# Latent attention on one core: the next batch's preparation moved to other slots of VectorE and GpSimd, and its last latent transposes to another PSUM bank

**Profiler page.** One profiled execution on the slowest core, in us unless ns is written; L12 is line 12 of the kernel. 1 busy time (PEld: TensorE's weight loads), 2 busy tenths in 40 slices (PEclk: granted clock), 3 DMA queues, 4 the chain that ended last, 5 costly groups with the idle time before them and its releaser, 6 DMA issues. The chain is left out here.

```text
span 3608.2 us, 89141 instructions
## 1 busy us (share of the span) xinstructions
PE 3313.0 (92%) x34218; PEld 2701.3 (75%) x34218; DVE 2425.1 (67%) x7923; ACT 1959.2 (54%) x4767; POOL 817.1 (23%) x827
## 2 busy tenths in 40 slices
PE   6888896999999999999999868888979999999999
PEld 5676774888888888888888756766757777777787
DVE  4665654778777777777777535565656767777764
ACT  2444453666666666666666524454545555555553
POOL 2322221222222222222222222222210111111100
PEclk8998997999999999999999978898989999999999
DMA  5000000000000000000000040000000000000000
GB/s 223 1 1 1 1 1 18 14 20 20 20 20 20 20 20 20 20 20 20 20 20 20 8 151 1 1 1 1 1 1 1 1 1 1 1 1 7 4 7 10
DMA packets 51336, 66.83 MB, mean 19 GB/s; under 512 B 4962, under 2 KB 40290, under 8 KB 49378
## 3 DMA queue, kind: packets, MB, share of 16 engines
q1 hardware_dynamic: 50914, 61.13, 5.3%
HBM read 58.56 MB, written 2.56 MB: 17 GB/s over the span
## 5 line engine op out<-in xcount | busy, mean ns | idle before, releaser
L1286 DVE SCALAR_TENSOR_TENSOR d_acc<-d_raw,d_taps,d_acc 128x255 f32<-128x255 f32 (+2 forms) x1152 | 642.9, 599 | 146.2 <-ACT d_raw L1276 132.6
L2355 ACT ACTIVATE s_probs<-s_probs,s_nmax 128x128 f32<-128x128 f32 (+1 forms) x768 | 280.7, 443 | 187.9 <-DVE s_nmax L186 187.3
L1511 ACT COPY d_power<-bank 128x768 f32<-128x768 f32 x320 | 259.0, 809 | 218.7 <-PE bank L1504 218.7
L702 POOL TENSOR_TENSOR a_q<-a_rope 64x512 f32<-64x512 f32 x128 | 164.0, 1281 | 738.7 <-DVE a_rope L692 384.7
L186 DVE CUSTOM_DVE_ANT_0 a_area<-bank,mask 128x128 f32<-128x128 f32 (+1 forms) x512 | 160.3, 355 | 241.8 <-PE bank L720 239.4
L739 ACT ACTIVATE a_area<-a_area,a_nmax 128x128 f32<-128x128 f32 (+1 forms) x512 | 226.6, 444 | 165.2 <-DVE a_nmax L186 164.1
L1274 ACT ACTIVATE d_acc<-bank,d_tap_bias,d_taps 128x256 f32<-128x256 f32 x384 | 196.0, 561 | 166.5 <-PE bank L1255 158.7
L186 DVE CUSTOM_DVE_ANT_0 s_probs<-bank,mask 128x128 f32<-128x128 f32 (+1 forms) x768 | 220.9, 353 | 61.7 <-PE bank L2336 60.6
L765 ACT COPY a_area<-bank 128x512 f32<-128x512 f32 (+1 forms) x260 | 140.1, 578 | 138.7 <-PE bank L756 138.1
L2377 DVE COPY s_probsT<-bank 128x384 f32<-128x384 f32 x192 | 106.0, 555 | 119.9 <-PE bank L2363 117.7
L692 DVE TENSOR_TENSOR a_rope<-bank,a_sinT 32x512 f32<-32x512 f32 x256 | 177.4, 693 | 5.6
(11 more groups left out here) (267 smaller groups left out, 8783.3 us busy)
## 6 DMA issues: line engine op xcount, KB each, us to landing
d_alpha<-d_alpha_rows SPq DMA_DIRECT2D x64, 256.0 KB, 3.5
d_g_decay<-d_running_rows SPq DMA_DIRECT2D x32, 258.0 KB, 3.4
a_w_o<-in_a_w_o SPq DMA_DIRECT2D x2, 2048.0 KB, 16.5
a_area<-in_a_q_nope SPq DMA_DIRECT2D x2, 1536.0 KB, 8.2
x<-in_x SPq DMA_DIRECT2D x8, 256.0 KB, 16.3
d_wk<-in_d_wk SPq DMA_DIRECT2D x1, 2048.0 KB
d_wq<-in_d_wq SPq DMA_DIRECT2D x1, 2048.0 KB
d_wv<-in_d_wv SPq DMA_DIRECT2D x1, 2048.0 KB
```

The costliest lines, as they stand in the source:

```text
L702: nc.gpsimd.tensor_tensor(q[CL:P, n % 2], rope1[CL:P], rope2[CL:P], ALU.add)\
L1286: last = nc.vector.scalar_tensor_tensor(out=acc[:, r % 3, j, d:T], in0=raw[:, r % 2, j, 0:T - d], scalar=taps[:, r // 2, h, 3 - d:4 - d], ...
L1511: nc.scalar.copy(power[:], b_step[:, :, 0:3 * P]).then_inc(g.step_out, 1)
L2355: last = nc.scalar.activation(own, own, ACT.Exp, scale=-1.0, bias=nmax[:, s % 2, t, i:i + 1])
```

**Starting point.**

| | before |
|---|---|
| median of three runs | 3618.64 us (3610.35 to 3619.7) |
| the profiled execution | 3609.97 us, span 3608.2 us |
| PE busy | 3313.0 us (92%) |
| DVE busy | 2425.1 us (67%) |
| ACT busy | 1959.2 us (54%) |
| POOL busy | 817.1 us (23%) |
| mean granted TensorE clock | 0.957 of full speed |

**Task.**

```python
xn    = layernorm(x)                                  # (8, 256, 256)
q     = rmsnorm(xn @ q_a) @ q_b                       # 192 latents -> 16 heads x (128 nope + 64 rope)
ckv, k_pe = split(xn @ kv_a, [64, 64])                # 64 latents, one shared rope key
k_nope, v = split(rmsnorm(ckv) @ kv_b, [128, 128])    # per head
query = concat(q_nope, rope(q_pe)); key = concat(k_nope, rope(k_pe))
probs = softmax(causal(query @ key.T * 192 ** -0.5))
x     = x + (probs @ v).reshape(8, 256, 2048) @ o_w
# ternary feed-forward of layer 0, interleaved batch by batch:
x     = x + layernorm(x) @ w_ternary + bias
```

**Patch.**

- VectorE: the normalization of x (p = 1, and for the ternary feed-forward p = 6) stands behind the slot's masked maxima instead of behind the rope products. The mean-square step of p = 4 stands ahead of that slot's rope products. The latents' normalization is cut in two: token tile 0 at the end of slot 4, tile 1 (with the copy of the values) in slot 5, ahead of its rope products. The reciprocal of the softmax sums now comes ahead of the layer-norm statistics.
- GpSimd: at p = 4 the latent step (rope of the shared key, RMS factors) stands ahead of the addition of the slot's rope products instead of behind it.
- TensorE and ScalarE: the last 64 rows of the latents q are transposed into the second half of bank `b_o`, which attention does not use, instead of into `b_prep`, so that these transposes do not wait for ScalarE's copy.

No arithmetic is added or taken away.

```diff
@@ -385,6 +385,7 @@
         b_prep, b_q, b_s, b_pT, b_o, b_y = (core.bank[0], core.bank[1], core.bank[3:5],
                                             [core.bank[5], core.bank[2]], core.bank[6],
                                             core.bank[7])
+        b_qT1 = b_o[0:QL1, T:2 * T]
         PAIRS_ALL = NB * PAIRS
 
 
@@ -560,11 +561,12 @@
             nc.vector.tensor_scalar(ms_eps[:], ms[:], 1e-6, None, ALU.add)\
                 .then_inc(g.ms_eps_ready.sem, 1)
 
-        def prep_norm_dve(dve, it):
-            dve.wait_ge(*g.rms_ready(it, 1))
-            dve.wait_ge(*g.latT_in_psum(it, 0))
-            dve.wait_ge(*g.v_ready(it, 0))
-            for t in range(NT):
+        def prep_norm_dve(dve, it, tiles):
+            for t in tiles:
+                if t == 0:
+                    dve.wait_ge(*g.rms_ready(it, 1))
+                    dve.wait_ge(*g.latT_in_psum(it, 0))
+                    dve.wait_ge(*g.v_ready(it, 0))
                 nc.vector.scalar_tensor_tensor(
                     out=q_tok[:, t], in0=lat[:, t, 0:QL], scalar=inv_rms[:, t, 0:1],
                     in1=norm_w[:, 0:QL], op0=ALU.mult, op1=ALU.mult).then_inc(g.norm_ready.sem, 1)
@@ -639,14 +641,14 @@
             pe.wait_ge(*g.norm_ready(it, 2 * NT))
             pe.wait_ge(*g.kpe_ready(it, 1))
             pe.wait_ge(*g.lat_ready(it, NT))
+            pe.wait_ge(*g.latT_ready(it, 0))
             for t in range(NT):
                 nc.tensor.transpose(b_prep[:, t * P:(t + 1) * P], q_tok[:, t, 0:P], core.ident[:])
                 last = nc.tensor.transpose(b_prep[:, T + t * P:T + (t + 1) * P], k_tok[:, t],
                                            core.ident[:])
             last.then_inc(g.latT_in_psum.sem, 1)
-            pe.wait_ge(*g.latT_ready(it, 1))
             for t in range(NT):
-                last = nc.tensor.transpose(b_prep[0:QL1, t * P:(t + 1) * P], q_tok[:, t, P:QL],
+                last = nc.tensor.transpose(b_qT1[:, t * P:(t + 1) * P], q_tok[:, t, P:QL],
                                            core.ident[:])
             last.then_inc(g.latT_in_psum.sem, 1)
 
@@ -657,7 +659,7 @@
             nc.scalar.copy(latT[:, half].rearrange("p a t -> p (a t)"), b_prep[:, :])\
                 .then_inc(g.latT_ready.sem, 1)
             act.wait_ge(*g.latT_in_psum(it, 2))
-            nc.scalar.copy(qT1[0:QL1, half], b_prep[0:QL1, 0:T]).then_inc(g.latT_ready.sem, 1)
+            nc.scalar.copy(qT1[0:QL1, half], b_qT1).then_inc(g.latT_ready.sem, 1)
 
         def prep_late_dve(dve, it):
             dve.wait_ge(*g.norm_ready(it, 2 * NT))
@@ -910,7 +912,7 @@
                 if after_attention:
                     ternary_row_sum_dve(dve)
                 prep_rms_dve(dve, -1)
-                prep_norm_dve(dve, -1)
+                prep_norm_dve(dve, -1, range(NT))
                 prep_late_dve(dve, -1)
                 if after_attention:
                     ternary_weight_dve(dve)
@@ -927,28 +929,30 @@
                     if n < PAIRS_ALL:
                         max_dve(dve, n, 0)
                         max_dve(dve, n, 1)
+                    if it + 1 < NB and p == 1:
+                        ln_normalize_dve(core, dve, mla_at(it + 1), it + 1)
+                    if ternary_in(it) is not None and p == 6:
+                        ln_normalize_dve(core, dve, ternary_at(ternary_in(it)), ternary_in(it))
                     if n > 1:
                         oT_dve(dve, n - 2)
+                    if it + 1 < NB:
+                        if p == 4:
+                            prep_rms_dve(dve, it)
+                        if p == 5:
+                            prep_norm_dve(dve, it, [1])
+                            prep_late_dve(dve, it)
                     if n + 2 < PAIRS_ALL:
                         rope_dve(dve, n + 2)
+                    if n < PAIRS_ALL:
+                        recip_dve(dve, n)
                     if it + 1 < NB:
                         if p == 0:
                             mla_stats_dve(dve, it + 1)
-                        if p == 1:
-                            ln_normalize_dve(core, dve, mla_at(it + 1), it + 1)
                         if p == 4:
-                            prep_rms_dve(dve, it)
-                        if p == 5:
-                            prep_late_dve(dve, it)
-                    if n < PAIRS_ALL:
-                        recip_dve(dve, n)
-                    if it + 1 < NB and p == 4:
-                        prep_norm_dve(dve, it)
+                            prep_norm_dve(dve, it, [0])
                     if ternary_in(it) is not None:
                         if p == 5:
                             ternary_stats_dve(dve, ternary_in(it))
-                        if p == 6:
-                            ln_normalize_dve(core, dve, ternary_at(ternary_in(it)), ternary_in(it))
                         if p == 7:
                             ternary_add_dve(dve, ternary_in(it))
                     if n > 1 and p == 1:
@@ -1013,14 +1017,14 @@
                 for n in range(PAIRS_ALL):
                     it, p = n // PAIRS, n % PAIRS
                     pool.wait_ge(*g.q_rope_ready(0, min(n + 2, PAIRS_ALL)))
+                    if it + 1 < NB and p == 4:
+                        prep_latent_pool(pool, it)
+                        pool.wait_ge(*g.rms_ready(it, 1))
                     if n + 2 < PAIRS_ALL:
                         rope_pool(pool, n + 2)
                         pool.wait_ge(*g.q_rope_ready(0, n + 3))
-                    if it + 1 < NB:
-                        if p == 0:
-                            ln_rstd_pool(core, pool, mla_at(it + 1))
-                        if p == 4:
-                            prep_latent_pool(pool, it)
+                    if it + 1 < NB and p == 0:
+                        ln_rstd_pool(core, pool, mla_at(it + 1))
                     if ternary_in(it) is not None:
                         if p == 5:
                             ln_rstd_pool(core, pool, ternary_at(ternary_in(it)))
```

**Predicted.** TensorE sets the latent attention's pace, stopping only for late preparation. In the first attention 63 us of waits and 24 us of clock go, 170 us in both; less 20 us of new waits, 150 us: 3469 us, range 3430 to 3520.

**Effect.** Run time went down by 5.6%.

The changed kernel takes 3414.01 us (median of four runs, 3412.92 to 3415.71) against 3618.28 us before: the ratio is 0.944, with a 95% interval of 0.9424 to 0.9456. That is 204 us less; the range of the prediction had its lower end at 3430 us. The two profiled executions, by whose rows the rest goes, differ by 195.1 us of span (3608.2 to 3413.1 us).

The account below looks back on a forecast made before the run.

Parts of the forecast that it names:

- The forecast of a faster kernel: Whole kernel: the change makes it faster, chance 0.94, against 0.03 for the same and 0.03 for slower.
- What bounds the kernel: Latent attention: TensorE sets the pace and stops only where the next batch's preparation is late.
- The waits: First latent attention: TensorE waits for normalized x (39.3 us), attention output (29.2 us), bank copy (4.7 us); some 63 us go.
- a wait of 6.2 us for one at the start: First attention's waits for normalized x: about 6 of the 39.3 us belong to the start and stay.
- The clock: First latent attention, behind each late normalization: TensorE loses 1.7 us at the lower clock level, 14 times, so 24 us.
- The new waits: Latent attention: normalization ahead of the attention output on VectorE holds TensorE up 1.5 us in each of 14 batches, 20 us.
- The case of a slower kernel: VectorE's earlier steps wait for GpSimd inputs, two or three times a batch for 4 us each: about 3640 us, chance 0.03.

**Why the prediction was right in its direction and missed the time.**

The prediction said: TensorE sets the pace of the latent attention; it waits there for the normalized x, for the attention output that VectorE makes behind a late normalization of the latents, and for a copy that frees a bank; the change takes these waits away, some 63 us in each of the two attentions, and 24 us of lower clock with them; new waits give back 20 us; 150 us remain, 3469 us, at least 3430. The forecast of a faster kernel held; the time was missed. The kernel took 3414.01 us, 204 us less than the 3618.28 us before it (ratio 0.944, interval 0.9424 to 0.9456).

**What bounds the kernel: right.** In the changed kernel TensorE is busy 52.16 of the 52.58 us of a batch, at full clock. The waits that earlier work on VectorE and GpSimd took away, 113.3 us, are TensorE's whole loss of idle time.

**The waits: right in place, and nearly in size.** The three waits of TensorE that were named, for the normalized x, for the attention output and for the copy that frees a bank, fell from 87.8, 58.5 and 10.8 us to 31.7, 12.1 and 0 us, 113.3 us together, or some 117 us without the new waits below, where the prediction had some 124 us; the whole fall of TensorE's idle time is 113.6 us. Almost all that is left of the first lies outside the repeated batches, 11.8 us of it at the first transpose of the program. The prediction took a wait of 6.2 us for one at the start; it stands behind the first attention, at 580 us, with one of 3.67 us ahead of it, and both stayed. Moving the latents' step alone back (the latents' RMS factors and normalization, on VectorE and GpSimd) cost 75.8 us, moving x's normalization alone back 80.7 us. Putting back GpSimd's order alone cost 59 us, in one run: before, GpSimd did its 1.27 us rope addition ahead of the latents' step, so that the RMS factors came when VectorE had been idle 3.81 us.

**The clock: the step that failed.** The prediction gave the lower clock level 1.7 us behind each late transpose of x, some 46 us in both attentions, and put it at nothing behind the other waits. TensorE's busy time for the same 34218 matmuls fell by 81.5 us. Behind the transposes of x the term was about right: in eleven batches TensorE had been busy 32.9 us longer there than in the changed kernel, some 42 us for 14 batches (an estimate, 32.9 x 14 / 11). What was left out is the stretch at p = 5, behind the wait for the attention output: 31.6 us in the same eleven batches, some 40 us for 14. The term was read from one batch of 64.57 us, and there this stretch ran at full clock (8.55 us busy, 8.27 us in the changed kernel). In nine of the eleven it did not: in the neighbouring batch, of 68.37 us, it took 12.37 us at a granted clock of 0.71, and the median of the latents' transposes was 421 ns before and 273 ns after.

The price of the clock is also a joint one, which a price for each wait cannot give. With x's normalization alone put back, the lower clock followed about one of its two waits in a batch. With the latents' step alone put back, slow matmuls lasted 3.6 us behind its 3.75 us wait. With the bank put back as well, which adds a wait of 0.68 us that ends about 5 us later, they lasted 9.7 us, and the kernel took 3538.82 us, 38 us more than the two parts' own costs (75.8 and 11.1 us) add to the changed kernel's 3414.01 us. The new bank, which the prediction priced at its waits of 0.7 us, was worth 51 us beside all the other waits (3567.84 us with x's normalization and the latents' step put back, against 3619.16 us for the kernel before on the same chip), and 11 us without them. Between these last two kernels the lower clock differs mainly behind the transposes of x at p = 6: 230.0 us of busy time in eleven batches with the old bank, 216.8 us with the new one.

The Trainium skill, in "TensorE: Matmul & The Clock Gate", section "What's actually happening", describes TensorE's clock as gated between 1.2 and 2.4 GHz by its own recent activity. The trace agrees: the same two score matmuls take 1.06 us in some stretches behind a wait and 0.60 us else, and the granted clock of a batch goes from 1.00 to 0.97 when x's normalization is put back and two waits of 2.1 us with it.

**The new waits: far too large.** The prediction charged 1.5 us to each of 14 batches, because VectorE now normalizes x ahead of the attention output and because the statistics make it late. VectorE is late as foreseen, but TensorE waits 0.30 us for it, once in a batch, some 4 us in all (14 x 0.3). Against the 195.1 us of the profiled executions the prediction was 45 us short: 36 us by the clock and 16 us by these waits, less some 7 us by which it put the other waits too high.

**The case of a slower kernel did not come about.** It supposed that the earlier steps would find GpSimd's factors not ready. In the batch shown GpSimd's factors were ready at 238.14 us (237.94 and 0.20), and VectorE came to its normalization at 239.49 us, behind its rope products, without a wait.

The main cause of the outcome, then: waits of TensorE at three places of the next batch's preparation went, 113 us, and the stretches at the lower clock level behind these waits, at the transposes of x and at p = 5, went with them, 82 us in the profiled executions. The three parts alone account for 167.6 us, the joint cost of the latents' step and the bank for another 38 us; together that is 205.5 us, beside the 204 us measured. That it closes so well may be in part chance, since x's normalization and the bank were not put back together without the latents' step. What stays open is why the clock fell behind the same wait in some batches and not in others.

**What to carry to other kernels.**

Where one engine sets the pace, look on the other engines for the step that stands behind independent work, and place it ahead: here the order of two blocks on GpSimd, an engine busy 23% of the span, was worth 59 us in one run. Price a wait of TensorE by its length and by the slow matmuls behind it, and read these in several repeats, since a stretch that happens to run at full clock in one batch hides them. Waits can have a joint price: here the short one, which costs 11 us alone, was worth about 50 us to remove while longer ones stayed, in two kernels (49 us beside the latents' step, 51 us beside all the others). Measure such parts in pairs.

**What the runs showed of the hardware.**

A wait of 0.68 us of TensorE, alone in a batch, left the granted clock at 1.00. In the kernel where it stood about 5 us behind a wait of 3.75 us, the slow stretch lasted 9.7 us, against 3.6 us in the kernel without it; how much of this is the short wait's doing is not shown, since the slow stretch behind the 3.75 us wait also lasted 5.8 us where no short wait followed and the waits for x were back. In the kernel with x's normalization put back, waits of 2.1 us were followed by the lower clock in about one case of two.

VectorE's normalization of x also became shorter by its move. Before, two such instructions took 1.68 us while GpSimd's rope addition was running; in the new place, with no addition beside them, 0.73 us. The timelines of VectorE and of GpSimd before, and of VectorE after:

```profile
188.55 1.68 DVE L172 TENSOR_SCALAR xn<-x,mean_var,rstd 128x256 f32<-128x256 f32 x2
```

```profile
188.77 1.31 POOL L702 TENSOR_TENSOR a_q<-a_rope 64x512 f32<-64x512 f32 x1 [3.29 <-DVE a_rope L692]
```

```profile
215.58 0.73 DVE L172 TENSOR_SCALAR xn<-x,mean_var,rstd 128x256 f32<-128x256 f32 x2
```

The difference is 0.95 us, of the 2.07 us that the transposes waited. The Trainium skill, in "SBUF — State Buffer", section "Who interferes with whom", says that a tensor_scalar in a two-port mode and a GpSimd instruction exclude each other for a whole instruction. The trace agrees as far as it goes: the second normalization had begun at 188.9 us, while GpSimd's addition was running, and ended at 190.23 us, only after the addition had ended at 190.08 us; whether it ran in a two-port mode no run here shows. In the new order a step of the latents' normalization runs beside the addition instead, and it is this one that is long, 1.30 us against 0.28 us for the same step without an addition beside it (at 239.79 and 242.90 us of the changed kernel).
